# A pipelined attention and feed-forward kernel: the second gelu at step 55, product v at its own body's head, and no unread matmuls in the steady bodies

## The diff under test

- `stay_busy` is no longer called at steps 3 and 34. Unread matmuls remain in bodies -1, 0 and 1 only.
- Product v of sequence `b` is computed at steps 0 and 1 of body `b`, six small matmuls in each step, in place of steps 31 to 34 of body `b - 1`. Its copy by VectorE follows at step 1, and GpSimd's placement of groups 0 to 2 stands first in its body.
- The second gelu (of layer h2) moves from step 34 to step 55. It reads a buffer of its own (`pre2`), and the copy of its result to `hid_b` moves from steps 44 and 46 to 57 and 59. The first gelu (of layer h1) now writes `gated`.
- Layer h1's third block goes from steps 52-59 to steps 54-55, its fourth from 60-63 to 56-59.
- `o_group` gets two buffers; `y_post` and `proj_out` get memory of their own.

```diff
 FILLS = (
-    [("w3", -3, "act", 1), ...
+    [("v", 0, "dve", 0), ("w3", -3, "act", 1), ...
-     ("k", 1, "act", 1), ("max2", 0, "act", 1), ("h2_3", -2, "act", 0), ("x2T", -1, "act", 0), ("v", 1, "dve", 1)]
+     ("k", 1, "act", 1), ("max2", 0, "act", 1), ("h2_3", -2, "act", 0), ("x2T", -1, "act", 0)]
...
-    + [("max3", 0, "act", 1), ("h1_0", -1, "act", 0), ("h1_1", -1, "act", 0), ("max0", 1, "act", 1),
-       ("h1_2", -1, "act", 0), ("h1_3", -1, "act", 0)]
+    + [("max3", 0, "act", 1), ("h1_0", -1, "act", 0), ("h1_1", -1, "act", 1), ("h1_2", -1, "act", 0),
+       ("max0", 1, "act", 0), ("h1_3", -1, "act", 1)]
...
-H1_STEPS = [(0, 44, 4), (1, 48, 4), (2, 52, 8), (3, 60, 4)]
+H1_STEPS = [(0, 44, 4), (1, 48, 4), (2, 54, 2), (3, 56, 4)]
...
+        pre2 = sb("pre2", [P, HC, N])
-        o_group = sb("o_group", [P, N])
+        o_group = sb("o_group", [P, 2, N])
-        y_post = o_chan[:, 0, :].rearrange("p (k c) -> p k c", c=C)
+        y_post = sb("y_post", [P, NT, C])
-        proj_out = o_chan[:, 1, :]
+        proj_out = sb("proj_out", [P, N])
...
@@ TensorE: fill
+                if u in (0, 1) and valid(b):
+                    bank = begin(b, "v") if u == 0 else fill_ps[:, bank_of("v"), :]
+                    for k in (2 * u, 2 * u + 1):
+                        last = split_product(bank[:, P * k:P * k + P],
+                                             [(lambda u: xT[:, u, P * k:P * k + P], lambda v: qkvp[:, v, 2 * C:3 * C])])
+                    if u == 1:
+                        last.then_inc(fill_done, 1)
-                if 31 <= u < 35 and valid(b + 1):
-                    k = u - 31
...
-                if u == 34 and valid(b - 1):
-                    stay_busy(b, "up0", 6)
-                if u == 3 and valid(b - 2):
-                    stay_busy(b, "h2_0", 6)
...
@@ ScalarE
-            def gelu(last):
+            def gelu(last, dst, src):
                 act.wait_ge(emptied["act"], last)
                 for half in (slice(0, 2), slice(2, 4)):
-                    nc.scalar.activation(acts[:, half, :], pre[:, half, :], ACT.Gelu).then_inc(gelu_done, 1)
+                    nc.scalar.activation(dst[:, half, :], src[:, half, :], ACT.Gelu).then_inc(gelu_done, 1)
...
-                    gelu(fill_count(b - 1, "h1_3", "act"))
+                    gelu(fill_count(b - 1, "h1_3", "act"), gated, pre)
-                if u == 34 and valid(b - 2):
-
-                    gelu(fill_count(b, "h2_3", "act"))
...
+                if u == 55 and valid(b - 2):
+
+                    if valid(b - 3):
+                        wait(act, last_lo_done, 2 * (b - 2))
+                    gelu(fill_count(b, "h2_3", "act"), acts, pre2)
-                if u in (44, 46) and valid(b - 2):
-                    half = (u - 44) // 2
+                if u in (57, 59) and valid(b - 2):
+                    half = (u - 57) // 2
-                if u in (47, 51, 59, 63) and valid(b - 1):
-                    o = (47, 51, 59, 63).index(u)
+                if u in (47, 51, 56, 61) and valid(b - 1):
+                    o = (47, 51, 56, 61).index(u)
...
@@ VectorE
+                if u == 1 and valid(b):
+                    dve.wait_ge(fill_done, fill_count(b, "v"))
+                    wait(dve, v_placed, 4 * b)
+                    nc.vector.tensor_copy(v_tok[:], tokens_of_bank("v")).then_inc(emptied["dve"], 1)
...
@@ GpSimd: body
+                for g in range(G - 1):
+                    place_v(b, g)
                 if valid(b - 2):
                     pool.wait_ge(hid_hi_done, 6 * (b - 2) + 6)
...
-                place_v(b + 1, 0)
...
-                place_v(b + 1, 1)
...
-                place_v(b + 1, 2)
```

More of the change, by code:

```diff
@@ L31 @@
 FILLS = (
-    [("w3", -3, "act", 1), ("w3T", -3, "dve", 1), ("h2_0", -2, "act", 0), ("xT", 1, "act", 1), ("max1", 0, "act", 1),
+    [("v", 0, "dve", 0), ("w3", -3, "act", 1), ("w3T", -3, "dve", 1), ("h2_0", -2, "act", 0), ("xT", 1, "act", 1), ("max1", 0, "act", 1),
      ("h2_1", -2, "act", 0), ("q", 1, "act", 1), ("proj", -1, "act", 1), ("projT", -1, "dve", 1), ("h2_2", -2, "act", 0),
-     ("k", 1, "act", 1), ("max2", 0, "act", 1), ("h2_3", -2, "act", 0), ("x2T", -1, "act", 0), ("v", 1, "dve", 1)]
+     ("k", 1, "act", 1), ("max2", 0, "act", 1), ("h2_3", -2, "act", 0), ("x2T", -1, "act", 0)]
     + [(f"{n}{o}", -1, e, bank) for o in range(HC) for n, e, bank in (("gate", "act", 1), ("up", "dve", 0))]
-    + [("max3", 0, "act", 1), ("h1_0", -1, "act", 0), ("h1_1", -1, "act", 0), ("max0", 1, "act", 1),
-       ("h1_2", -1, "act", 0), ("h1_3", -1, "act", 0)]
+    + [("max3", 0, "act", 1), ("h1_0", -1, "act", 0), ("h1_1", -1, "act", 1), ("h1_2", -1, "act", 0),
+       ("max0", 1, "act", 0), ("h1_3", -1, "act", 1)]
 )
 H2_STEPS = [(0, 4, 4), (1, 8, 4), (2, 12, 8), (3, 20, 10)]
-H1_STEPS = [(0, 44, 4), (1, 48, 4), (2, 52, 8), (3, 60, 4)]
+H1_STEPS = [(0, 44, 4), (1, 48, 4), (2, 54, 2), (3, 56, 4)]
 MAX_TURNED = {10: 1, 26: 2, 43: 3, 58: 4}
@@ L186, in build @@
         max_moved = [sem(f"max_moved{g}") for g in range(G)]
-        o_moved = sem("o_moved")
+        o_moved = [sem(f"o_moved{half}") for half in (0, 1)]
         out_stored = sem("out_stored")
@@ L329, in move_o @@
                     return
-                wait_apart(sp, (o_emptied, 4 * j + g + 1), (o_scaled, j),
-                           *([(emptied["act"], fill_count(j, "x2T", "act"))] if valid(j - 1) else []))
+                wait_apart(sp, (o_emptied, 4 * j + g + 1), (oT_split, j))
                 for i in range(4):
                     h = 4 * g + i
-                    sp.dma_start(o_chan[D * h:D * h + D], o_group[32 * i:32 * i + 2 * D, :]).then_inc(o_moved, 16)
+                    sp.dma_start(o_chan[D * h:D * h + D], o_group[32 * i:32 * i + 2 * D, g % 2, :]).then_inc(o_moved[g % 2], 16)
             def body(b):
@@ L340, in body @@
                 move_max(b, 1)
-                move_max(b, 2)
                 if valid(b + 2) and (not isinstance(b, int) or b + 2 >= 1):
@@ L344, in body @@
                     sp.dma_start(x_in[:], xr[b + 2]).then_inc(x_in_loaded, 16)
+                if valid(b - 3):
+                    wait_apart(sp, (out_added, b - 2))
+                    sp.dma_start(outr[b - 3], y_out[:]).then_inc(out_stored, 16)
+                move_o(b, 0)
+                move_max(b, 2)
                 if valid(b):
@@ L347, in body @@
                     sp.dma_start(x_res[:], xr[b]).then_inc(x_res_loaded, 16)
-                if valid(b - 3):
-                    wait_apart(sp, (out_added, b - 2))
-                    sp.dma_start(outr[b - 3], y_out[:]).then_inc(out_stored, 16)
                 move_kq(b + 1, 0)
-                move_o(b, 0)
                 move_o(b, 1)
@@ L375, in turn_weights, with keep_busy @@
                 last.then_inc(wT_turned, 1)
-            def keep_busy(n):
+            def keep_busy(n, bank=0):
                 for _ in range(n):
-                    nc.tensor.matmul(fill_ps[:, 0, :], qkvp[:, 0, :P], qkvp[:, 0, :], start=True, stop=True)
+                    nc.tensor.matmul(fill_ps[:, bank, :], qkvp[:, 0, :P], qkvp[:, 0, :], start=True, stop=True)
             def stay_busy(b, name, n):
@@ L392, in early @@
                 if b == -1 and u >= 40 and u % 2:
-                    keep_busy(3)
-                if b == 0 and u % 4 == 1:
+                    if u == 41:
+                        pe.wait_ge(emptied["act"], fill_count(b, "k", "act"))
+                    keep_busy(3, 1)
+                if b == 0 and u % 4 == 1 and u > 1:
                     pe.wait_ge(w_lo, min(u // WEIGHT_STEP, TURNED) + 1)
-                    keep_busy(4)
+                    if u == 57:
+                        pe.wait_ge(emptied["act"], fill_count(b, "max3", "act"))
+                    keep_busy(4, u // 57)
                 if b == 0 and u % WEIGHT_STEP == 2:
                     n = u // WEIGHT_STEP
+                    if n == 0:
+                        pe.wait_ge(emptied["dve"], fill_count(b, "v", "dve"))
                     if n < TURNED:
@@ L401, in early @@
                     else:
-                        keep_busy(2)
+                        keep_busy(2, u // 57)
                 if b == 1 and 4 <= u < 30 and u % 2:
+                    if u == 5:
+                        pe.wait_ge(emptied["dve"], fill_count(b, "v", "dve"))
                     keep_busy(3)
@@ L487, in fill @@
                     split_product(begin(b, f"{name}{o}"), [(lambda u: w[:, u, 0, P * o:P * o + P], lambda v: x2T[:, v, :])]).then_inc(fill_done, 1)
-                if u >= 44 and valid(b - 1):
+                if u >= 44 and any(c[1] <= u < c[1] + c[2] for c in H1_STEPS) and valid(b - 1):
                     if u < 47:
@@ L584, in empty_o @@
                 act.wait_ge(pv_done, 16 * j + 4 * g + 4)
-                wait(act, o_moved, 64 * (4 * j + g))
-                nc.scalar.activation(o_group[:], o_ps[:], ACT.Identity).then_inc(o_emptied, 1)
-            def gelu(last):
```

(38 more changed lines are left out.)

## The program it belongs to

```python
def attn(x):                                   # per sequence
    q, k, v = split_heads(x @ qkv_w + qkv_b)
    a = softmax(q @ k.T * scale)
    return (a @ v) @ proj_w + proj_b

def ffn(x):                                    # tlin: x @ w.T * s, w in {-1, 0, 1}
    h = silu(tlin(x, w1)) * tlin(x, w2)        # 128 -> 512
    h = gelu(tlin(h, h1))                      # 512 -> 512, exact gelu
    h = gelu(tlin(h, h2))                      # 512 -> 512
    return tlin(h, w3)                         # 512 -> 128

x = x + layernorm(attn(layernorm(x)))
x = x + layernorm(ffn(layernorm(x)))
```

## Baseline

| | |
|---|---|
| time, median of 3 runs | 1497.65 us (1497.51 to 1498.94) |
| profiled execution | 1498.16 us, span 1496.3 us |
| mean granted TensorE clock | 0.978 |
| TensorE busy | 1391.3 us (93%) |
| VectorE busy | 1103.9 us (74%) |
| ScalarE busy | 999.7 us (67%) |
| GpSimd busy | 498.1 us (33%) |

### One profiled run, no edit

The page is one execution under the profiler, slowest core; times in us unless marked ns, Lnnn a source line. Parts: engine busy times, 40 slices in busy tenths (PEclk is TensorE's granted clock), DMA queues, the critical chain, the costliest instruction groups (busy, mean ns, idle before and its releaser), DMA issues. The chain is left out here.

```text
span 1496.3 us, 25443 instructions
## 1 busy us (share of the span) xinstructions
PE 1391.3 (93%) x7474; PEld 705.6 (47%) x7474; DVE 1103.9 (74%) x1903; ACT 999.7 (67%) x1670; POOL 498.1 (33%) x633
## 2 busy tenths in 40 slices
PE   7989999999999999999999999999999999999775
PEld 4444444544445454444445454444545444444453
DVE  4868778787968788687878878696878878684431
ACT  0555678677677777777677777767777767767331
POOL 2102224233433423333433423343342333332223
PEclk9999999999999999999999999999999999999988
DMA  5030312112120312112030211212031211200000
GB/s 133 13 58 15 57 18 48 26 40 37 34 37 14 60 18 48 30 36 38 13 57 15 57 22 41 34 33 36 14 60 18 50 28 30 40 19 12 11 0 15
DMA packets 54325, 51.17 MB, mean 34 GB/s; under 512 B 10232, under 2 KB 36216, under 8 KB 54264
## 3 DMA queue, kind: packets, MB, share of 16 engines
q1 hardware_dynamic: 54272, 50.50, 17.8%
HBM read 11.61 MB, written 4.19 MB: 11 GB/s over the span
## 5 line engine op out<-in xcount | busy, mean ns | idle before, releaser
L825 DVE TENSOR_REDUCE maxes<-s_ps 128x2 f32<-128x1024 f32 x506 | 615.3, 1216 | 250.6 <-PE s_ps L539 249.8
L675 ACT ACTIVATE probs<-sT_ps 128x512 f32<-128x512 f32 x1024 | 556.9, 599 | 299.5 <-PE sT_ps L520 297.6
L520 PE MATMUL sT_ps<-q_rows,k_rows 26*128 26x512 f32 x1024 | 278.0, 499 | 12.6 <-ACT probs L675 9.4
L552 PE MATMUL o_ps<-probs,v_cols 128*16 128x512 f32 x2048 | 274.3, 608 | 1.6 <-ACT o_group L586 1.6
L539 PE MATMUL s_ps<-k_rows,q_rows 24*128 24x512 f32 x1012 | 254.2, 498 | 17.5 <-DVE maxes L825 13.6
L520 PEld LDWEIGHTS sT_ps<-q_rows,k_rows 26*128 26x128 f32 x1024 | 103.7, 183 | 336.0 <-issue 192.8
L420 PE MATMUL fill_ps<-hid_a,h1T 128*128 128x512 f32 x768 | 228.4, 424 | 22.6 <-DVE hid_a L713 14.2
L420 PE MATMUL fill_ps<-hid_a,h2T 128*128 128x512 f32 x768 | 229.8, 418 | 4.9 <-ACT pre L579 4.7
L420 PEld LDWEIGHTS fill_ps<-hid_a,h1T 128*128 128x128 f32 x768 | 134.2, 192 | 86.2 <-issue 33.0
L420 PEld LDWEIGHTS fill_ps<-hid_a,h2T 128*128 128x128 f32 x768 | 132.6, 190 | 50.6 <-issue 21.5
L579 ACT ACTIVATE pre<-fill_ps,sh 128x512 f32<-128x512 f32 x128 | 88.0, 688 | 91.8 <-PE fill_ps L420 90.5
(11 more groups left out here) (102 smaller groups left out, 1645.1 us busy)
## 6 DMA issues: line engine op xcount, KB each, us to landing
q_rows<-q_split SPq DMA_DIRECT2D x256, 48.0 KB
k_rows<-k_split SPq DMA_DIRECT2D x256, 48.0 KB
o_chan<-o_group SPq DMA_DIRECT2D x256, 32.0 KB
x_in<-in_L_attn_x SPq DMA_DIRECT2D x16, 256.0 KB, 3.0
x_res<-in_L_attn_x SPq DMA_DIRECT2D x16, 256.0 KB, 3.3
out_x<-y_out SPq DMA_DIRECT2D x16, 256.0 KB, 3.2
q_rows<-max_rows SPq DMA_DIRECT2D x128, 8.0 KB
gated<-in_L_ffn_h_w SPq DMA_DIRECT2D x1, 1024.0 KB, 8.1
```

The lines of the kernel that those rows point to most:

```text
L520: nc.tensor.matmul(sT_ps[:, sT_bank(u), :], k_rows[strip, g, P * kt:P * kt + P], q_rows[strip, g, :], start=True, stop=True).then_inc(sT_d ...
L552: last = nc.tensor.matmul(o_ps[32 * i:32 * i + 2 * D, :], v_cols[:, kt, 4 * g + i, :], probs[:, t % 2, i, :], start=(kt == 0), stop=(kt == 3))
L675: nc.scalar.activation(probs[:, t % 2, i, :], sT_ps[:, sT_bank(u), :], ACT.Exp, scale=SCALE).then_inc(exp_done, 1)
L825: nc.vector.reduce_max(maxes[:, g % 2, qt, i:i + 2], banks, AX.X).then_inc(max_done, 1)
```

## Expected

TensorE looked like the limit, in a fixed order on every engine. Terms summed to +0.85 us a body, 12 us over 14 bodies, less about 4 from the tail: 1505 us predicted, range 1470 to 1526.

## On the chip

The edit cost 3.9% of the run time.

The changed kernel took 1556.05 us (median of 4 runs, 1547.56 to 1562.5), against 1497.58 us for the kernel before in the same runs: the ratio is 1.0388, with a 95% interval of 1.0336 to 1.0439. It is 58 us slower, where 1505 us had been forecast. The diff also puts SyncE's transfers in another order, which the list of changes above leaves out.

The account below looks back on a forecast made before the run.

Parts of the forecast that it names:

- The sum: Per body: -0.25 (gate product), -1.1 (gelu's old place), +2.1 (steps 52 to 63), +0.1 (head waits on GpSimd), giving +0.85 us.
- The unread matmuls are padding: Mid-body, the unread matmuls (and v) only fill the wait for x2T; at the head, v replaces six: about 0.
- The gain at the old place: Middle of body: gate product about 0.25 us earlier without unread matmuls and v; gelu leaving steps 34 to 37 gains 1.1 us.
- The loss at the end of the body: Steps 52 to 63: the first layer's new plan takes 15.4 us in place of 13.3, so 2.1 us lost a body.
- The distance of 1.89 us between two pairs without layer matmuls: Steps 52 to 63: score pairs wait for the previous maximum, so steps without layer matmuls do not get shorter than 1.89 us.
- The head: Body's start: v replaces six unread matmuls while scores wait for ScalarE behind the first gelu, about 0; GpSimd waits add 0.1 us.
- the stretch behind the last one: The kernel's tail, with less work in it after the change, gives back about 4 us.

Follow-up runs that it names:

- padded: Changed kernel plus unread matmuls: three small at each of steps 31 to 34, six large at 34, two at each of 52, 53, 60 to 63; 1518.64 us.
- unread matmuls elsewhere: Changed kernel plus twelve unread matmuls in each steady body, two at each of steps 52, 53 and 60 to 63; 1545.49 us, ratio 1.0334.

## Looking back

### Why the prediction was wrong

**The main cause is the move of the second gelu from step 34 to step 55.** Two runs show it from both ends. Moved alone in the kernel before, it made it 41 us slower (1538.5 against 1497.5 us, ratio 1.0281). With the layer's old steps, the changed kernel took 1549.5 us with the gelu at step 55 and 1501.7 us with it back at step 34: 48 us. For that, GpSimd also had to wait for VectorE's low half; without this wait the two engines collided, since v's placement by GpSimd no longer stood between them, and the kernel took 1592.0 us. In the changed kernel itself they do not collide: VectorE's two instructions take 0.43 and 0.69 us there, against 2.41 and 2.71. In both pairs the loss lies in steps 52 to 63: 17.6 us with the gelu at step 55, 13.8 us with it at step 34. Of these 3.8 to 3.9 us a body, the 3.4 us at the lower clock level that follow at steps 57 to 59 can make up at most 1.7 us (an estimate: the lower level is half the upper one), so over 2 us are the stop itself: the kernel before has no low stretch there, and the move brings both. The 41 us have one part that the full change is spared: a wait of 1.8 us a body for the single `o_group` buffer, which there takes back what steps 32 to 35 win.

What else the change does is small. Without its unread matmuls alone the old kernel took 5.5 us more (1501.8 against 1496.2 us). The change without the moved gelu and the new layer steps, and with GpSimd held back, took 4.2 us more (1501.7 against 1497.5 us), product v, the further buffers and the new order of SyncE's transfers included. The new layer steps account for some 7 us (1549.5 to 1556.1 us), but the intervals overlap, so it may be nothing.

**The step that failed was to price the waits as idle time only, at full clock.** The sum had no term for TensorE's clock, and it took the gelu's own cost at step 55 as nothing. The changed kernel has the lower level for 10.2 us of each 89.9 us body, against 1.1 us before. With unread matmuls added at all steps where TensorE had few, and no wait taken away, the changed kernel fell from 1556.1 to 1518.6 us, which is inside the forecast range. So some 37 of the 58 us lost are the clock's price (in part brought by the moved gelu, so this is not to be added to the 41 or 48 us above). That the added matmuls helped in another way, by shifting the engines against each other, was not excluded, but the time came back where the low stretches had been. By the trace this price was paid in three places. The wait for x2T, the normalised input of the gate product (1.73 us), left steps 33 to 35 with few matmuls, and the gate product and the output matmuls behind it ran at 0.50: steps 32 to 39 took 13.4 us, and 11.5 us when padded. Steps 52 and 53 without layer matmuls left the twelve matmuls of steps 54 and 55 at the lower level, 4.59 us. And in four of the twelve bodies measured, steps 62 and 63 were followed by a low stretch over the next body's head: on average 8.4 us for its first four steps, 7.3 us when padded.

The Trainium skill, "TensorE: Matmul & The Clock Gate", section "HAM oscillation — how this bites in real kernels", describes a kernel whose every tile starts cold after a wait. The trace agrees in kind: a low stretch comes at step 35 in all twelve bodies and at step 55 in ten. Its case has waits of about 3 to 5 us. Here one wait of 1.73 us, among shorter ones and steps with few matmuls, was in front of a low stretch.

**"The unread matmuls are padding" was right for the old kernel and wrong for the new one.** Taking them out alone cost 5.5 us, though the clock fell to 0.962: the low stretch came at step 35, under the gelu, when ScalarE held up the next exponentials anyway, and bodies with it took about 0.4 us more than the old kernel's undisturbed ones. In the changed kernel the gelu is gone from there, and steps 32 to 39 take 2 us more with the low stretch than padded. That TensorE has become the limit at just those steps is the likely reason. The forecast judged each part of the change against the old schedule and added them up; the two are not independent.

**The gain at the old place was put at 0.25 us for the unread matmuls and v and 1.1 us for the gelu, a body.** Padded, the changed kernel shows 1.7 us (13.16 to 11.47 us for steps 32 to 39). The size was fair. Unpadded, nothing was left of it (13.43 us).

**The loss at the end of the body was put at 2.1 us, for the right steps and with half the reason.** The sum took it all from the layer's new plan, as 15.4 us against 13.3 us for steps 52 to 63, two numbers that do not follow from the rows shown with it (the kernel before measures 13.8 us). The distance of 1.89 us between two pairs without layer matmuls was right (1.89 us measured). But steps 52 to 63 cost 3.2 us more even when padded (16.95 against 13.76 us), and 3.8 us more with the old layer steps (17.60 us). So the gelu alone is enough for a loss of this size, and the sum had put its cost at the new place at nothing. What the new plan would cost without the gelu was not run. The gelu's two table loads and two halves (4.6 us) hold back the exponentials, three banks hold the transposed scores, and each engine runs a fixed list, so TensorE stands in front of the next score: for 2.35 us where the gelu was moved alone. At step 34 the same block of 4.6 us made TensorE stand for 0.52 us, since it had first the wait for x2T and then gate, up and output matmuls. The new plan covers the stop at step 55 with twelve matmuls, and pays for it with steps without any around them.

**At full clock the sum had the sign and half the size.** It gave +0.85 us a body; the padded kernel shows +1.8 us (85.27 to 87.03). The head was rightly put at about 0 (41.4 against 41.3 us for steps 0 to 31, padded). The clock adds 2.9 us (to 89.93). Outside the bodies the first exponential came 6.9 us later than before and the stretch behind the last one was 7.3 us shorter, where 4 us had been put down; these cancel.

### What to carry to other kernels

A long ScalarE instruction is best where TensorE waits for something else or has other work listed in front of its next score; moved to where the next score comes soon, its whole length has to be covered. Unread matmuls are judged in the schedule in which they will be missing: look at which engine is the limit right behind the wait that they fill. The same 3.4 us at the lower clock cost about 0.4 us a body where ScalarE was held by a gelu and up to 1.5 us at another step, and a kernel with a mean clock of 0.947 (1501.7 us) was faster than one with 0.971 (1538.5 us). If a trace shows the granted clock falling at the same step of every body, pad those steps once and measure: the difference shows what the clock costs, apart from the waits.

### What the runs showed of the hardware

Two engines that share no data slowed each other. While GpSimd split `hid_b` (5.08 us for two instructions), VectorE's copy of 128x512 took 2.41 us instead of 0.43, and its subtraction 2.71 us instead of 0.69; with GpSimd made to start later, both were back at 0.43 and 0.69 us, and the kernel went from 1592.0 to 1501.7 us. The Trainium skill, "SBUF — State Buffer", section "SBUF: two separate sides", says of the port pair that VectorE and GpSimd share that it is an exclusive lock: whichever starts first holds it for the whole instruction, and the other blocks. For VectorE it names instructions in a two-port mode or with two inputs in SBUF. The trace agrees: GpSimd's two instructions each began first, and VectorE's ended 0.29 and 0.55 us after them. In which mode the copy ran, no run here shows. So the order of GpSimd's list can protect an engine that it never synchronises with: in the kernel before, a placement of v of 2.04 us happened to stand in between.

The clock answered to steps with few matmuls, not to one long gap alone. With unread matmuls at steps 52, 53 and 60 to 63, the low stretches there went, but those at steps 34 to 36 grew from 3.4 us in most bodies to 6.8 us in nearly all.

Many bodies with low stretches came out at the same few lengths. The changed kernel with unread matmuls elsewhere, the one with the old layer steps, and the old one with the gelu moved have bodies of 88.7 to 88.8 us in 11, 11 and 9 cases of twelve, and six of the twelve of the changed kernel itself take 88.8 to 89.1 us. The old kernel without its unread matmuls has 85.3 us in most, and the one in which GpSimd and VectorE collided 92.1 or 92.2 us. These lengths lie 3.4 us apart, and 3.4 us is also the shortest low stretch in each of these traces. Bodies without a low stretch have other lengths, 84.9 us before and 86.6 us when padded, and some with one do not fit: the other six of the changed kernel take 87.2 to 94.5 us. Whether the clock's changes hold the bodies to such lengths was not tried and stays open. If they do, a part's price read from these kernels (the 41, 48 and 7 us above) is rounded by it, and equal times of two such kernels say little of their parts.
